# A second PSUM buffer for the feed-forward's first linear, and a narrower wait in the K projection

**Trace summary.** One profiled execution on the slowest core, in us unless ns is written; L12 is line 12 of the kernel. 1 busy time (PEld: TensorE's weight loads), 2 busy tenths in 40 slices (PEclk: granted clock), 3 DMA queues, 4 the chain that ended last, 5 costly groups with the idle time before them and its releaser, 6 DMA issues.

```text
span 5943.0 us, 39077 instructions; the slowest of 8 cores (5905.0 to 5943.0 us)
## 1 busy us (share of the span) xinstructions
PE 3002.0 (51%) x11897; PEld 1185.0 (20%) x12112; DVE 1089.3 (18%) x2064; ACT 1621.7 (27%) x3121; POOL 217.7 (4%) x404
## 2 busy tenths in 40 slices
PE   1278544454555666322155455554655546455464
PEld 0033211222322333111011111111211112111121
DVE  1100011111111000222022222222122221222212
ACT  4432123222222222222022222222222222222222
POOL 0001110000100111000000000000000000000000
PEclk9999876777877888655566666666666566666666
DMA  1112122222222222222000100001000010100100
GB/s 55 53 36 80 68 94 64 73 69 75 83 70 80 83 81 79 63 73 71 11 22 11 39 18 18 28 11 46 11 22 24 11 43 14 32 15 11 46 11 25
DMA packets 129701, 270.18 MB, mean 45 GB/s; under 512 B 29718, under 2 KB 70934, under 8 KB 129500
## 3 DMA queue, kind: packets, MB, share of 16 engines
q1 hardware_dynamic: 74460, 137.62, 7.6%
q0 software_dynamic: 32000, 104.88, 5.5%
q10 hardware_dynamic: 23040, 25.18, 1.2%
HBM read 208.89 MB, written 58.72 MB: 45 GB/s over the span
## 4 chain that ended last, share of the span: by engine, by line
PE 46%; ACT 18%; DVE 14%; issue 12%; DMA 8%; ACTq 1%; SPq 1%; DVEq 0%; POOLq 0%; POOL 0%
PE PB L762 10%; PE PB L830 7%; PE PB L387 5%; PE PB L420 4%; DVE stp L119 4%; ACT L134 2%; DVE zbuf L787 2%; DVE zbuf L781 2%; ACT gT L808 2%; PE PB L229 2%; PE PB L803 2%; PE PB L630 2%; ACT expT L396 2%; ACT wT L636 2%; PE PB L481 1%
## 5 line engine op out<-in xcount | busy, mean ns | idle before, releaser
L762 PE MATMUL PB<-wT,hTb 128*128 128x512 bf16 x1488 | 602.9, 572 | 613.4 <-DVE zbuf L787 585.0
L121 ACT ACTIVATE sqd<-PB 128x1024 bf16<-128x1024 f32 x160 | 163.7, 1023 | 1187.7 <-DVE stp L119 1173.3
L830 PE MATMUL PB<-gT,wT 128*128 128x512 bf16 x1488 | 427.5, 438 | 32.6 <-ACT raT L820 28.8
L119 DVE TENSOR_REDUCE stp<-PB 128x1 f32<-128x1024 f32 x160 | 195.7, 1223 | 1203.6 <-PE PB L774 922.5
L762 PEld LDWEIGHTS PB<-wT,hTb 128*128 128x128 bf16 x1536 | 183.6, 129 | 1016.0 <-issue 985.5
L387 PE MATMUL PB<-qbuf,kT 128*128 128x256 bf16 x2176 | 312.2, 291 | 28.9 <-DMA qbuf<-qTs 28.9
L803 PE MATMUL PB<-ident,g_sb 128*128 128x128 bf16 x768 | 114.4, 294 | 386.3 <-ACT g_sb L794 247.8
L847 DVE TENSOR_TENSOR hTf<-PB,hTf 128x512 f32<-128x512 f32 x192 | 132.7, 691 | 860.4 <-PE PB L842 856.7
L420 PE MATMUL PB<-vbuf,expT 128*128 128x512 bf16 x1016 | 282.8, 400 | 12.2 <-issue 12.2
L396 ACT ACTIVATE expT<-PB 128x256 bf16<-128x256 f32 x272 | 104.2, 383 | 646.6 <-PE PB L387 646.4
L387 PEld LDWEIGHTS PB<-qbuf,kT 128*128 128x128 bf16 x2176 | 226.5, 104 | 126.4 <-issue 41.0
(11 more groups left out here) (100 smaller groups left out, 3550.0 us busy)
## 6 DMA issues: line engine op xcount, KB each, us to landing
vbuf<-vs POOLq DMA_DIRECT2D x272, 256.0 KB, 2.9
qwt<-qw SPq DMA_DIRECT2D x48, 512.0 KB, 3.5
xtile<-x SPq DMA_DIRECT2D x32, 512.0 KB, 3.5
x_res<-x SPq DMA_DIRECT2D x32, 512.0 KB, 4.8
x2s<-x_sb ACTq DMA_DIRECT2D x32, 512.0 KB, 5.0
x2res<-x2s SPq DMA_DIRECT2D x32, 512.0 KB, 3.7
out<-x2res POOLq DMA_DIRECT2D x32, 512.0 KB, 2.9
gmb<-gm SPq DMA_DIRECT2D x24, 512.0 KB, 3.7
```

The source lines that it names most:

```text
L119: t1 = emit("v", lambda e: e.reduce_sum(out=m_ap, in_=src_ap, axis=AX.X), deps + war)
L121: t2 = emit("s", lambda e: e.activation(out=sqd[:, 0:W], in_=src_ap, func=AF.Square, accum_out=sq_ap), deps + war + (t1,))
L762: e.matmul(pY[:, oc * 512:(oc + 1) * 512], hTb[:, j * 512 + ssi * 128: j * 512 + (ssi + 1) * 128], wT[:, l1 * NJ * 1024 + j * 1024 + oc * 512:
L830: tmm = emit("t", lambda e, j=j, oo=oo, l2=l2, zsl=zsl: e.matmul(pZ[:, zsl * 512:(zsl + 1) * 512], wT[:, l2 * NJ * 1024 + j * 1024 + oo * 128:
```

**Timings so far.**

| | before |
|---|---|
| time, median of 2 runs | 5951.65 us (5939.48 to 5963.81) |
| profiled execution, time | 5944.51 us |
| its span on the slowest core (core 6) | 5943.0 us |
| TensorE matmul busy | 3002.0 us (51%) |
| VectorE busy | 1089.3 us (18%) |
| ScalarE busy | 1621.7 us (27%) |
| chain that ended last, by engine | PE 46%, ACT 18%, DVE 14%, issue 12%, DMA 8% |
| stretch 2960 to 5943 us (feed-forward): TensorE / VectorE / ScalarE busy | 1608.76 / 673.20 / 829.47 us |
| mean granted TensorE clock in that stretch | 0.63 |
| stretch 340 to 460 us (K projection): TensorE busy, clock | 111.06 of 120 us, 1.00 |

**Computes.**

```python
x = x + _layernorm(attn(_layernorm(x), Wq, Wk, Wv, Wo))
x = x + _layernorm(ffn(_layernorm(x), ...))

def attn(x, Wq, Wk, Wv, Wo):
    q, k, v = x @ Wq, x @ Wk, x @ Wv            # one head of 1024
    a = softmax(where(causal, q @ k.T, -max) / 32)
    return (a @ v) @ Wo

def _qlora_linear(x, q, scale, bias, la, lb):   # rank 32
    w = (q / 7.5 - 1.0) * repeat(scale, 16, axis=1)
    return x @ w.T + bias + (x @ la.T) @ lb.T

def ffn(h):
    for blk in range(3):
        y = _qlora_linear(h, ...2 * blk)
        y = gelu(_layernorm(y) * gamma + beta)
        h = _qlora_linear(y, ...2 * blk + 1) + h
    return h
```

**Change tried.**

`pY` becomes two PSUM tensors, PB0 for even subtiles and PB1, shared with `pZ`, for odd ones, with a release token for each. Odd subtiles also wait for the last readers of `pZ`, and the second linear also waits for the last reader of PB1. In the K projection, a group of matmuls now waits for the last transposed tile of its own 512 tokens.

```diff
-                        dep0 = (xnT_ready(0, NT), pP_rd[psl]) + tuple(wk_toks)
+                        dep0 = (xnT_tok[(NJ - 1, tc * 4 + 3)],
+                                pP_rd[psl]) + tuple(wk_toks)
...
-            pY = PB0
+            pYs = [PB0, PB1]
             pZ = PB1
...
-            pY_rd = B_done
+            pY_rd = [B_done, B_done]
...
                     for ssi in range(4):
-                        dep0 = (wT_tok[l1], tra, bi_tok[l1], t_ones1, pY_rd) + hb_tok
+                        pY = pYs[ssi % 2]
+                        dep0 = (wT_tok[l1], tra, bi_tok[l1], t_ones1,
+                                pY_rd[ssi % 2]) + hb_tok
+                        if ssi % 2 == 1:
+                            dep0 = dep0 + tuple(pZ_rd)
...
-                        pY_rd = ts2
+                        pY_rd[ssi % 2] = ts2
...
                     for oo in range(NJ):
                         zsl = oo % 2
-                        dep0 = (wT_tok[l2], tra2, bi_tok[l2], pZ_rd[zsl]) + tuple(gt_evs)
+                        dep0 = (wT_tok[l2], tra2, bi_tok[l2], pZ_rd[zsl],
+                                pY_rd[1]) + tuple(gt_evs)
```

More of the change, by code:

```diff
@@ L760, in build @@
                             for j in range(NJ):
-                                tmm = emit("t", lambda e, j=j, oc=oc, ssi=ssi, l1=l1:
-                                           e.matmul(
+                                tmm = emit("t", lambda e, j=j, oc=oc, ssi=ssi, l1=l1,
+                                           pY=pY: e.matmul(
                                     pY[:, oc * 512:(oc + 1) * 512],
@@ L768, in build @@
                                     dep0 if (oc == 0 and j == 0) else ())
-                            tmm = emit("t", lambda e, oc=oc, ssi=ssi, l1=l1: e.matmul(
+                            tmm = emit("t", lambda e, oc=oc, ssi=ssi, l1=l1, pY=pY:
+                                       e.matmul(
                                 pY[:, oc * 512:(oc + 1) * 512],
@@ L773, in build @@
                                 start=False, stop=False), ())
-                            tmm = emit("t", lambda e, oc=oc, l1=l1: e.matmul(
+                            tmm = emit("t", lambda e, oc=oc, l1=l1, pY=pY: e.matmul(
                                 pY[:, oc * 512:(oc + 1) * 512],
@@ L780, in build @@
                             pY[:], 1024, (tmm,))
-                        ts1 = emit("v", lambda e, m_ap=m_ap: e.scalar_tensor_tensor(
+                        ts1 = emit("v", lambda e, m_ap=m_ap, pY=pY: e.scalar_tensor_tensor(
                             out=zbuf[:], in0=pY[:], scalar=m_ap,
```

**Effect.** Faster: a run takes 10.9% less time than it did.

The changed kernel takes 5330.29 us (median of 11 runs, 5284.11 to 5373.38), the kernel before 5964.44 us (10 runs, 5939.48 to 6016.31). The ratio is 0.8911, 95% interval 0.8868 to 0.8954. The profiled executions give 5288.28 against 5944.51 us, a ratio of 0.8896.

A forecast was written before the change was run, and what follows sets the result against it. It took the feed-forward's serial matmuls and normalisation as the bound, with the normalisation chain alone setting the period after the change. (15.6 - 9.2) x 72, about 460 us, gave 5490 us, range 5410 to 5560.

The forecast's parts named there:

- the normalisation chain would set the new period: Feed-forward, two buffers: GELU's end after L787 2.44 us, square to L787's end 6.64, 0.1 between, so 9.2 us per subtile.
- The new wait of the odd subtiles for the readers of `pZ`: Feed-forward: claimed to cost nothing, as pZ's readers finish a block earlier and L830 starts long after the last L787.
- The K projection: Its first matmuls start only after the last weight load, at 341.50 + 4.95 us, so nothing gained there.
- a subtile's matmuls before, taken as 7.5 us: Feed-forward: L762's 602.9 us over 96 subtiles, 6.3 us each, with two short closing matmuls about 7.5 us (estimate).
- the wait of 8.1 us: Feed-forward: TensorE's wait for the normalisation after three subtiles of each block, 72 times, 585.0 us in all.
- a period of 15.6 us: Feed-forward, one buffer: the old time per subtile, about 8.1 us of wait plus 7.5 us of matmuls.
- whether the matmuls would fit under the new period: Feed-forward: slow matmuls of 9.1 us were said to just fit under the new 9.2 us.
- a danger: Second matmuls of every block: half clock adds about 13 us each, over 300 us, time near 5830; within 2%: chance 0.04.
- forecast gain of 460 us: Feed-forward: (15.6 - 9.2) us saved in each of 72 periods, about 460 us, giving 5490 us.

**Why the direction was right and the gain larger than forecast.**

**The main cause of the outcome.** The first linear's matmuls no longer stand in line with the normalisation of the subtile before. Before, 72 times, matmuls and normalisation added up to 16.65 us a subtile; now the matmuls run beneath the normalisation, and a subtile takes 8.98 us. That is 552.5 of the 656 us saved in the profiled feed-forward (the medians of the whole kernel differ by 634 us). With both PSUM tensors in use but that wait kept, the kernel took 5945.53 us, as before (ratio 1.0004). With one of the three waits in each block freed, that period fell to 8.97 us and the other two stayed at 15.9 and 16.0 us.

**The mechanism held.** The forecast said that the normalisation chain would set the new period, at 9.2 us, since `zbuf` is single and ScalarE's square stands behind GELU. It is 8.98 us, and the chain of waits runs through a whole period without a matmul; the 0.2 us less is that the square starts 0.1 us ahead of GELU's recorded end, where the forecast added 0.1 us. The matmuls' own speed hardly matters there any more: they take 4.7 us at the full 2.4 GHz, 9.0 us at 1.2 GHz, and with either the periods stay between 8.95 and 9.31 us. The new wait of the odd subtiles for the readers of `pZ` cost nothing, as forecast: in all 24 blocks the second subtile's matmuls follow the first's without a gap.

**The K projection.** The forecast gave it nothing, because the last weight load released its first matmuls. It gave nothing: the first matmuls start at 348.04 us, before at 347.76, and the run with the feed-forward's wait kept (ratio 1.0004) had the K projection's edit too.

**The step that failed: a subtile's matmuls before, taken as 7.5 us.** The forecast added the wait of 8.1 us and this term to a period of 15.6 us. The term came from busy time divided by all 96 subtiles, 6.3 us, with an estimate for two short closing matmuls. A subtile has four of these, and with them all 96 subtiles average 7.9 us. Above all, the 72 subtiles that stand behind a wait are the slow ones: 8.4 us on average, against 6.3 us for the 24 first subtiles of a block. TensorE had been idle for 8 us before each of them and the granted clock was near half (0.57 over three subtiles). The forecast itself read 9.1 us off one such subtile, but used it only to see whether the matmuls would fit under the new period. The period before was therefore 16.65 and not 15.6 us, worth 75 us, 65 of them by this term; the new period, 0.2 us shorter than forecast, adds 16 us.

**What was missed altogether: the clock outside these waits, 108.7 us.** The forecast had no term for it. It priced the clock only as a danger, that it might be held at half through the second linear, at some 13 us a block that no row shows (and 24 x 13 = 312 us would lead to 5800 us, not to the 5830 us that it names). It went the other way. The feed-forward's mean clock rose from 0.63 to 0.73; the second linear fell from 23.1 to 20.5 us a block, and the first subtile and the first low-rank product of a block by 1.3 and 0.7 us. That this is the clock and not the new order was shown with the old order: with the idle waits filled by matmuls that do no useful work, the second linear took 494.2 us in sum, as in the changed kernel (492.4) and not as before (553.9). The same run took 5628.13 us in all, so the clock alone reaches about half of the gain. The two shares overlap: 209 us of what it reaches lies in the periods, which the change shortens in any case. It does not reach the rest: with the strict order a period stayed at 13.0 us or more, 4.0 us above that of the changed kernel, and 72 x 4.0 = 290 us is what only the overlap gives (an estimate).

The three parts, 75 + 16 + 109 us, make up the 200 us between the forecast gain of 460 us and the 660 us of the blocks' sum.

The Trainium skill, "TensorE: Matmul & The Clock Gate", section "What's actually happening", says that a gate lets TensorE run at 1.2 GHz when idle or cold and at 2.4 GHz when busy; this case's traces agree on the two levels, with 9.0 us at a granted clock of 0.50 and 4.7 us at 1.00 for the 20 matmuls of a subtile. They also show that being busy was not enough by itself: those 9.0 us, without a gap between the matmuls, ran at 0.50 to their end. The same page of the Trainium skill, section "HAM oscillation — how this bites in real kernels", reports for one thin-M kernel, after its loop had been restructured against DMA waits, that adding PSUM double-buffering brought no further gain; here it brought a ratio of 0.8911, and the measurement decides for a kernel whose accumulator is held through a long normalisation.

**What to carry to other kernels.**

When an accumulator is held through a long chain on other engines, a second one can take the shorter of the two out of every period, as it did here: price the period as the sum before and the longer one after, with the matmul time of exactly those instances that stand behind the wait, not of the average. Where TensorE's waits shrink, look also for stages after them that run at half clock now, and count what they get back. Matmuls without use in the waits are a cheap test of how much of a gain is clock and how much is order.

**What was unexpected of the hardware.**

The clock's gain reached work that the change doesn't touch. The transposes just ahead of the second low-rank product and the second linear ran near half clock in both kernels (a mean of 0.54 before and 0.50 after, over the 24 blocks of the slowest core). From the first matmul of that low-rank product, the same work in both, it took 12.1 us on average before and 6.4 us after until the clock stayed at 1.00. So 10 of the 24 second linears ran at 1.00 from end to end in the changed kernel, and none before. One second linear before and one after, in the view by windows:

```profile
4175.55:4199.00 23.45, 22.26 (x78) 7.00 (x78) 5.53 (x8) 4.47 (x8) 0.00 (x0) 0.84 0.00 1
3135.55:3155.20 19.65, 18.61 (x78) 6.35 (x78) 5.53 (x8) 4.33 (x7) 0.00 (x0) 1.00 0.00 0
```

Why the clock rises sooner there is not shown. In these rows, neither TensorE's busy time nor the idle time before it decides alone. In the kernel before, behind 8.21 us of idle time, 8.96 us of matmuls without a gap ran at 0.50 to the last (4139.85 to 4148.81 us); the last subtile of every block was like it, at 0.50 to 0.52. In the changed kernel, behind 3.81 us of idle time, the first eight matmuls took 3.40 us instead of 1.90, and the next eight ran at 1.00. With one wait freed, behind as much as 12.68 us of idle time, the first eight took 3.57 us and the next eight 1.90 us.
